# Steps of a selective scan's segment moved between five engines' queues

**Profiler page.** The page is one execution under the profiler, slowest core; times in us unless marked ns, Lnnn a source line. Parts: engine busy times, 40 slices in busy tenths (PEclk is TensorE's granted clock), DMA queues, the critical chain, the costliest instruction groups (busy, mean ns, idle before and its releaser), DMA issues.

```text
span 504.2 us, 7003 instructions
## 1 busy us (share of the span) xinstructions
PE 450.5 (89%) x2300; PEld 222.4 (44%) x2300; DVE 436.9 (87%) x503; ACT 388.4 (77%) x712; POOL 361.5 (72%) x197
## 2 busy tenths in 40 slices
PE   4693689999989899999999999989899898999996
PEld 3542344344434444444434344434344343366655
DVE  7997687989999999989898989999999989847555
ACT  3474688889898888888898989898888887855530
POOL 0353266888989899888888888989899987744200
PEclk9996779999999999999999999999999999999999
DMA  8505624445536444545555545646444555354201
GB/s 267 164 1 177 255 90 166 173 166 174 198 142 244 146 188 167 209 172 174 208 198 199 194 187 194 225 161 241 156 178 166 204 214 209 116 173 133 73 12 42
DMA packets 24146, 85.16 MB, mean 169 GB/s; under 512 B 3629, under 2 KB 13998, under 8 KB 15662
## 3 DMA queue, kind: packets, MB, share of 16 engines
q1 hardware_dynamic: 22082, 81.31, 45.1%
q0 software_dynamic: 1152, 3.15, 2.2%
q10 hardware_dynamic: 876, 0.26, 0.3%
HBM read 80.90 MB, written 3.80 MB: 168 GB/s over the span
## 4 chain that ended last, share of the span: by engine, by line
PE 55%; DVE 17%; POOL 10%; ACT 10%; issue 6%; DMA 1%; SPq 0%; POOLq 0%; DVEq 0%; ACTq 0%
PE ps L1363 28%; PE ps L1342 10%; POOL big L511 8%; DVE big L1034 7%; PE ps L1440 5%; ACT big L645 4%; ACT ps L661 4%; POOL du L501 2%; DVE xe L954 2%; DVE big L843 2%; PE ps L1258 2%; PE ps L1297 2%; PE ps L1449 1%; PE ps L1381 1%; PE ps L1372 1%
## 5 line engine op out<-in xcount | busy, mean ns | idle before, releaser
L511 POOL TENSOR_TENSOR big<-big 128x1024 f32<-128x1024 f32 x128 | 300.6, 2362 | 42.3 <-DVE big L1034 39.7
L1363 PE MATMUL ps<-big,cf 128*128 128x512 f32 x512 | 240.4, 604 | 10.9 <-POOL big L511 10.9
L1034 DVE TENSOR_TENSOR_SCAN big<-ps,carry,big 128x512 f32<-128x512 f32 x192 | 236.7, 1269 | 15.5 <-ACT ps L661 14.3
L661 ACT ACTIVATE ps<-dl,na 128x512 f32<-128x512 f32 x256 | 176.7, 698 | 25.7 <-DVE big L1034 24.5
L645 ACT ACTIVATE big<-ps 128x512 f32<-128x512 f32 x252 | 135.9, 596 | 22.1 <-PE ps L1342 22.0
L1363 PEld LDWEIGHTS ps<-big,cf 128*128 128x128 f32 x512 | 91.9, 190 | 126.0 <-issue 94.6
L1342 PE MATMUL ps<-bd,dut 32*128 32x256 f32 x1024 | 76.2, 412 | 9.0 <-issue 3.5
L1034 DVE TENSOR_TENSOR_SCAN big<-ps,big 128x512 f32<-128x512 f32 x64 | 75.7, 1212 | 9.6 <-ACT ps L661 9.1
L1342 PEld LDWEIGHTS ps<-bd,dut 32*128 32x128 f32 x1024 | 48.4, 190 | 58.2 <-issue 31.8
L501 POOL TENSOR_TENSOR du<-dl,u 128x512 f32<-128x512 f32 x15 | 19.1, 1271 | 25.4 <-DVE dl L995 25.4
L1010 DVE TENSOR_TENSOR bd<-ps,cf 128x512 f32<-128x512 f32 x50 | 33.1, 666 | 1.8 <-PE ps L1342 1.8
(11 more groups left out here) (188 smaller groups left out, 357.5 us busy)
## 6 DMA issues: line engine op xcount, KB each, us to landing
big<-crow SPq DMA_DIRECT2D x64, 1024.0 KB, 4.7
big<-wsum SPq DMA_DIRECT2D x24, 128.0 KB, 2.1
big<-wsum POOLq DMA_DIRECT2D x24, 128.0 KB, 2.4
big<-tokrow SPq DMA_DIRECT2D x2, 1024.0 KB, 6.7
big<-wr SPq DMA_DIRECT2D x1, 2048.0 KB, 11.7
wsum<-big SPq DMA_DIRECT2D x1, 2048.0 KB, 7.6
wes<-wsum SPq DMA_DIRECT2D x16, 128.0 KB, 4.2
h_t<-z SPq DMA_DIRECT2D x8, 128.0 KB, 2.2
```

The source lines that it names most:

```text
L511: pool.tensor_tensor(pv[:, at % NPV], hb[:, s % 2, 2 * j:2 * j + 2, :], cr[:, blk % NCR, n:n + 2, :], ALU.mult).then_inc(p_done, 1)
L661: act.activation(ps[:, AB + st % NA, :], dl[:, s % 3, :], ACT.Exp, scale=na[:, k * N + n:k * N + n + 1]).then_inc(a_ready, 1)
L1034: dve.tensor_tensor_scan(h, way(ps[:, AB + st % NA, :]), h, initial, ALU.mult, ALU.add).then_inc(scan_done, 1)
L1363: pe.matmul(ps[:, YB, :], con("cen128"), pv[:, at % NPV, w, :], start=False, stop=stop).then_inc(sum_done, 1)
```

**Timings so far.**

| | before |
|---|---|
| time, median of 3 runs | 507.82 us (507.26 to 508.02) |
| the profiled execution's own time | 505.88 us |
| its span in the profile | 504.2 us |
| TensorE matmul (PE) busy | 450.5 us, 89% |
| VectorE (DVE) busy | 436.9 us, 87% |
| ScalarE (ACT) busy | 388.4 us, 77% |
| GpSimd (POOL) busy | 361.5 us, 72% |
| scans (L1034) | 256 of about 1.2 to 1.3 us |
| products with C (L511) | 128 of 2.36 us |
| granted TensorE clock, mean | 0.979 |

**Reference program.**

```python
delta = softplus(dts + dt_b)                  # (b, k, 128 channels, token), k = 2 directions
def step(h, inp):
    dt, ut, bt, ct = inp
    h = exp(dt[..., None] * A) * h + (dt * ut)[..., None] * bt[:, :, None, :]   # 16 states n
    y = einsum('bkdn,bkn->bkd', h, ct)
    return (h, y)
out_y = ys + Dvec * xs
y = out_y[:, 0] + flip(out_y[:, 1])           # then a layer norm over the channels, a gate, a projection
```

**Patch.** Clamp and delta stand one step sooner in VectorE's queue, and Exp and Ln are put at a step each in ScalarE's. The copying of y and that of the transposed delta * u stand one step sooner, and the C rows' copy too. The copies of the second and third part of b, two and two over two steps before, are spread over three steps, and stand behind the other copies of their step. Of the three diagonals that VectorE builds, two stand together behind scan 13 and the third behind scan 15. The last pair of products in a segment is made as two products of one state each, with a semaphore for the first.

```diff
@@ -86,8 +86,8 @@
         at = {(0, 2): (0, 0, 0, 0), (0, 3): (2, 2, 2, 2), (1, 0): (4, 4, 5, 5), (1, 1): (7, 7, 8, 8),
               (1, 2): (10, 10, 11, 11), (1, 3): (14, 14, 15, 15)}
     elif s + 1 < NSEG:
-        at = {(s + 1, 0): (1, 1, 2, 2)}
-        at.update({(s + 1, i): (4 * i + 2, 4 * i + 2, 4 * i + 3, 4 * i + 3) for i in range(1, 4)})
+        at = {(s + 1, 0): (1, 1, 2, 2), (s + 1, 1): (6, 6, 7, 8), (s + 1, 2): (10, 11, 11, 12),
+              (s + 1, 3): (14, 14, 15, 15)}
     else:
         at = {}
     return [(n, t, i, g) for (t, i), steps in at.items() for g, n in enumerate(steps)]
@@ -281,8 +281,8 @@
 
         b_ready, b_copied, b_copied_v, a_ready, scan_done = (sem(n) for n in (
             "b_ready", "b_copied", "b_copied_vector", "a_ready", "scan_done"))
-        p_done, sum_done, y_taken = (sem(n) for n in (
-            "p_done", "sum_done", "y_taken"))
+        p_done, p_half, sum_done, y_taken = (sem(n) for n in (
+            "p_done", "p_half_done", "sum_done", "y_taken"))
 
         q_sq, q_var, q_ln, q_rs, q_t1, q_t, q_o = (sem(n) for n in (
             "y_squared", "y_var", "y_ln", "y_rstd", "y_scaled", "y_gated", "o_ready"))
@@ -507,9 +507,16 @@
                 n = 2 * j % CN
                 pool.wait_ge(c_loaded[blk % NCR], 16 * (blk // NCR + 1))
                 opt_ge(pool, sum_done, 2 * (at - NPV + 1), at >= NPV)
-                pool.wait_ge(scan_done, 2 * at + 2)
-                pool.tensor_tensor(pv[:, at % NPV], hb[:, s % 2, 2 * j:2 * j + 2, :], cr[:, blk % NCR, n:n + 2, :],
-                                   ALU.mult).then_inc(p_done, 1)
+                if j < NP - 1:
+                    pool.wait_ge(scan_done, 2 * at + 2)
+                    pool.tensor_tensor(pv[:, at % NPV], hb[:, s % 2, 2 * j:2 * j + 2, :], cr[:, blk % NCR, n:n + 2, :],
+                                       ALU.mult).then_inc(p_done, 1)
+                else:
+
+                    for w, done in enumerate((p_half, p_done)):
+                        pool.wait_ge(scan_done, 2 * at + w + 1)
+                        pool.tensor_tensor(pv[:, at % NPV, w], hb[:, s % 2, 2 * j + w, :], cr[:, blk % NCR, n + w, :],
+                                           ALU.mult).then_inc(done, 1)
 
 
             def diagonal(s):
@@ -592,10 +599,13 @@
             act.preload_act_table_set("natural_log_exp_and_others")
 
 
-            def softplus(s):
+            def softplus_exp(s):
 
                 act.wait_ge(x_min, s + 1)
                 act.activation(xe[:], xe[:], ACT.Exp).then_inc(x_exp, 1)
+
+            def softplus_ln(s):
+
                 act.wait_ge(x_exp, s + 1)
                 act.activation(xe[:], xe[:], ACT.Ln, bias=1.0).then_inc(x_ln, 1)
 
@@ -706,9 +716,11 @@
                         act.wait_ge(q_w, q + 1)
                         act.activation(fa[:, q, :], ps[:, early_var[q], :], ACT.Relu, bias=chn("bi")).then_inc(q_f0, 1)
 
-            softplus(0)
+            softplus_exp(0)
+            softplus_ln(0)
             copy_dut(0)
-            softplus(1)
+            softplus_exp(1)
+            softplus_ln(1)
             act.wait_ge(neg_a, 1)
             act.wait_ge(eps_set, 1)
             for g in (0, 2):
@@ -728,22 +740,24 @@
                         carry_on(s, 0)
                     if n == 1 and s == 0:
                         copy_dut(1)
-                    if n == 4 and s > 0 and s % (2 * CQ) != CQ:
+                    if n == 3 and s > 0 and s % (2 * CQ) != CQ:
                         take_y(s - 1)
+                    if n == (6 if s == 0 else 4) and s + 2 < NSEG:
+                        softplus_exp(s + 2)
                     if n == (6 if s == 0 else 5) and s + 2 < NSEG:
-                        softplus(s + 2)
-                    if n == 10 and s + 2 < NSEG and segment(s + 2)[1] == 0:
-                        copy_c(s + 2)
-                    for step, t, i, g in copies(s):
-                        if step == n:
-                            copy_b(t, i, g)
+                        softplus_ln(s + 2)
                     if n == 9 and s + 2 < NSEG and brought(s + 2):
                         bring_b(s + 2)
+                    if n == (10 if s == 0 else 9) and s + 2 < NSEG and segment(s + 2)[1] == 0:
+                        copy_c(s + 2)
                     if n == 12 and s + 2 < NSEG and by_rows(s + 2) and not brought(s + 2):
                         save_b(s + 2)
                     if n == 12 and 2 < s + 2 < NSEG and not by_rows(s + 2):
                         copy_bt(s + 2)
-                    if n == 13 and s + 2 < NSEG:
+                    for step, t, i, g in copies(s):
+                        if step == n:
+                            copy_b(t, i, g)
+                    if n == (13 if s == 0 else 12) and s + 2 < NSEG:
                         copy_dut(s + 2)
                     if s == NSEG - 2 and n == 8:
                         act.wait_ge(bg_ready, 1)
@@ -1068,14 +1082,15 @@
                     scan(s, n)
                     if s == 0 and n < 4:
                         diagonal(1, n)
-                    if n == (5 if s == 0 else 3) and s + 2 < NSEG:
+                    if n == (5 if s == 0 else 2) and s + 2 < NSEG:
                         clamped(s + 2)
-                    if n == (8 if s == 0 else 7) and s + 2 < NSEG:
+                    if n == (8 if s == 0 else 6) and s + 2 < NSEG:
                         delta(s + 2)
-                    if s + 2 < NSEG and n == (11 if brought(s + 2) else 13):
+                    if n == 13 and s + 2 < NSEG:
                         diagonal(s + 2, 0)
-                    if n > 13 and s + 2 < NSEG:
-                        diagonal(s + 2, n - 13)
+                        diagonal(s + 2, 1)
+                    if n == 15 and s + 2 < NSEG:
+                        diagonal(s + 2, 2)
                     if s == NSEG - 1:
                         early(n)
 
@@ -1357,8 +1372,11 @@
             def add_up(s, j):
 
                 at = s * NP + j
-                pe.wait_ge(p_done, at + 1)
                 for w in range(2):
+                    if w == 0 and j == NP - 1:
+                        pe.wait_ge(p_half, s + 1)
+                    else:
+                        pe.wait_ge(p_done, at + 1)
                     stop = j == NP - 1 and w == 1 and s % (2 * CQ) != CQ - 1
                     pe.matmul(ps[:, YB, :], con("cen128"), pv[:, at % NPV, w, :], start=False, stop=stop
                               ).then_inc(sum_done, 1)
```

**After the run.** The edit saved 3.1% of the run time.

| | before | after |
|---|---|---|
| time, median | 507.82 us (505.73 to 508.28) | 491.58 us (491.30 to 492.52) |
| ratio to before, 95% interval | | 0.9692 (0.9668 to 0.9715) |
| the profiled execution's own time | 505.88 us | 491.30 us |
| its span in the profile | 504.2 us | 489.6 us |
| TensorE busy | 450.5 us, 89% | 453.3 us, 93% |

What follows compares the result with a forecast made beforehand. TensorE was taken as nearest to the bound, its waits a ceiling of 17 us over 13 segments; counting 0.5 us a segment, 6.5 us, gave 501.3 us, 8 times in 10 between 496.5 and 507.0.

Steps and rivals of the forecast that it cites:

- The bound: Where the change acts: TensorE, busy 22.87 of 24.00 us, comes nearest to being the bound; its 1.13 us idle can be won.
- the term per segment: Over the 13 segments that the whole change touches: a gain of 0.5 us a segment, 6.5 us, giving 501.3 us.
- a ceiling of 1.3 us: TensorE's waits: about 14 us in 10.4 segments, 1.3 us each, or 17 us over 13 segments.
- the discount: From the 1.3 us ceiling to 0.5 us a segment, since the next engine's wait takes the place of one that goes.
- Handing on: When one wait goes the next engine's takes its place, VectorE's work being barely shorter; hence 0.5 us a segment.
- VectorE's 14.4 us: VectorE's waits for a decay, worst behind the copies of C and b; spread over three steps, most goes.
- The last pair as two products: End of a segment: costs GpSimd a little, but it has slack; the second half is done about 1.1 us sooner.
- The way to slower: Copies ahead of a decay, two diagonals delaying a scan 0.6 us: 0.3 us a segment, 511.7 us; slower by over 0.2%: 0.13.

**Why the prediction was too cautious.**

**The main cause.** TensorE worked through its queue in order and waited for two things that other engines delivered a step late. One was y, which ScalarE copies out; TensorE waited for it in ten of the twelve segments compared, 5.6 us in all. The other was what follows from delta: the C rows, a product that TensorE makes from it in five of the segments (1.6 us), and GpSimd's product, which stands behind its delta * u (8.7 us). With y, delta's chain (clamp, Exp, Ln, delta) and the copy of the transposed delta * u a step sooner, and nothing else changed, TensorE's waits in twelve segments went from 16.5 to 4.4 us and these segments from 282.4 to 269.9 us. This kernel took 493.2 us against 507.3 us, 14.0 of the 16.2 us that the whole change brought; in the whole change the waits are 3.4 us and the segments 268.6 us.

**The bound was read rightly.** The prediction named TensorE as nearest to full, with 1.13 us idle in 24 us, and its waits as what could be won: about 14 us from 150 to 400 us, or 17 us in 13 segments. By the rows of that stretch the waits for y, the C rows and GpSimd's product add up to 15.1 us, a little more. After the change TensorE is busy 23.95 of 24.00 us in a like stretch, and the kernel is 16.2 us faster. This follows the Trainium skill, in Perfetto Trace Analysis, Optimization Strategy: find the gaps on the most-contended engine, see what blocks it, and make that dependency start sooner. The trace agrees, and adds that both dependencies had to be moved. The Trainium skill, in Perfetto Trace Analysis, Identifying the Most-Contended Engine, does not take matmul busy time as the measure of how close a kernel is to the roofline and names, beside the share of peak FLOP/s, the busy share of the weight loads instead: that went from 44% to 46% here. So the 93% say that the queue is full as it is scheduled, not that the matmuls are at their best.

**The step that failed is the size of the term per segment.** The prediction took 0.5 us a segment out of a ceiling of 1.3 us, for "when one wait goes the next engine's takes its place, since VectorE's work is barely shorter". Measured were 1.15 us a segment, 13.84 us in twelve. Two things were wrong in the discount. First, VectorE's work was indeed no shorter than TensorE's, but it left as much room: over the twelve segments of the kernel before VectorE was busy 265.7 and TensorE 265.3 of 282.5 us, some 17 us short of the time each. After the change a segment with C rows takes about 22.8 us with TensorE full, and one without about 22.1 us with VectorE all but full, where they took 24.1 and 23.2 us. Second, VectorE's waits were for the most part not a limit of its own. In a segment with C rows scan 12 waited 1.04 us for a decay, the decay stood behind copies of b, the copies waited for a burst, and the burst stood on TensorE behind the C rows that waited for delta. With only the earlier steps put in, and the copies left bunched, VectorE's waits fell from 16.1 to 6.7 us. A wait that is the echo of another cannot take its place when that one goes.

**Handing on is real, but between the parts of the change.** With y alone copied out a step sooner the kernel took 507.65 against 507.88 us: TensorE's 5.6 us of waits for y went, and its waits for delta's C rows and for GpSimd's product grew by 5.0 us. With delta's chain alone a step sooner it took 500.4 us, and the waits for y grew from 5.6 to 7.3 us. In the five segments with C rows delta's chain alone brought 0.7 us and y alone 0.0 us, against 5.4 us with both and the earlier copy of the transposed delta * u, a copy whose own share was not run by itself. A discount for handing on fits a change that moves one of the two; this one moved both. The prediction had each of these waits in its list, and did not ask whether any late delivery would be left to take over.

**The copies of b.** The prediction expected most of VectorE's 14.4 us to go by spreading the copies. Spread alone they changed nothing that can be measured (506.57 us, ratio 0.9984, interval 0.9958 to 1.001), and VectorE's waits over twelve segments went from 16.1 to 17.3 us: ScalarE then stood idle 1.10 us for the late burst ahead of its copies. On top of the earlier steps the spread copies brought 0.9 us in twelve segments.

**The last pair as two products.** The prediction counted no gain for it, only that its second half would be done sooner. With the last pair made as one product again, and the rest of the change kept, the twelve segments took 268.62 against 268.60 us: no difference.

**The way to slower.** It was to be the copies and the two diagonals that hold up a decay and a scan near the end of the segment. In a segment with C rows of the kernel after, VectorE waits 0.23 and 0.30 us ahead of scans 12 and 13, and not at all behind the two diagonals; this costs nothing there, since TensorE has no gap.

**What to carry to other kernels.**

Where engines work through queues in order, list the waits of the fullest engine along one period, and ask for each what comes next in its queue: closing one late delivery can be worth little if a second one, further on, stays at its place in time (here 0.1 us for y alone and 5.7 us for delta's chain alone), and closing all of them can be worth most of the sum (here 12.6 us, of 16.5 us of waits). Before a wait on a second engine is counted as the next limit, follow its chain back: if it leads to a wait of the first engine, it will go along with it. What the second engine limits for certain is its own work in a period, added up without gaps (here 22.1 us of 23.5 us a segment).

**What the runs showed of the hardware.**

The start of the kernel, which the change hardly touches, moved between runs by about as much as the smaller effects here. Between 40 and 70 us, in the kernel before and after (columns: window, us, then busy PE, PEld, DVE, ACT, POOL, granted clock, DMA share, GB/s):

```profile
40.00:70.00 30.00, 16.58 (x105) 9.27 (x105) 20.96 (x30) 17.92 (x33) 10.15 (x6) 0.66 0.56 203
```
```profile
40.00:70.00 30.00, 18.48 (x107) 11.39 (x107) 19.60 (x29) 16.43 (x30) 7.70 (x6) 0.51 0.48 182
```

At 0.51 TensorE is nearly all the time at its lower level, 1.2 GHz; at 0.66 part of the stretch was at 2.4 GHz. A burst of 16 products took 2.09 us at the lower level and 1.15 us at the higher one, as in these two lines of the same burst, before and after:

```profile
57.80 1.15 PE L1342 MATMUL ps<-bd,dut 32*128 32x256 f32 x16
```
```profile
58.29 2.09 PE L1357 MATMUL ps<-bd,dut 32*128 32x256 f32 x16
```

In both runs TensorE had idled, 6.58 and 5.49 us, for delta * u just before 46.9 and 46.5 us. From the second segment's delta to the third's took 17.63 us in the run of before and 19.99 us in that of after, so the profile of after shows some 2 us less gain than the two kernels have in their segments and behind them. The third segment's delta to the end took 431.1 us before (504.2 less 73.12) and 414.5 us after (489.6 less 75.15). It varies for one kernel as well: the kernel with only the earlier steps took 491.89 us in its run with a mean clock of 0.979, and 493.08 to 493.59 us in its three with 0.968. Which of the two a run gets was not tried. A difference of 1 us in this kernel is therefore better read from a fixed stretch of the trace, such as the twelve segments, than from the medians.
